# A decoder layer in a six-phase pipeline: one half of the attention exponentials moves to the head of the step

## The diff under test

On TensorE the scores of the high half (`p3_scores(..., 1)`) move to the head of `step`; on ScalarE its exponential (`p3_exp(..., 1)`) moves there too, ahead of the latent copy, the centring and the scaling. `p4_gv` on ScalarE is parted in two. On GpSimd the negative mean is computed ahead of the inverse deviation. The store of the queries becomes two stores, one for each sequence of the pair, each with its semaphore, and the loads of each sequence wait for its own. Cut to these:

```diff
@@ SyncE
-                sp.dma_start(q_scr[u].rearrange("k p q -> p k q"),
-                             qpart[u][:].rearrange("p b a q -> p (b a) q")).then_inc(q_out[u], 16)
+                for b in range(2):
+                    sp.dma_start(q_scr[u][NPART * b:NPART * (b + 1)].rearrange("k p q -> p k q"), qpart[u][:, b]).then_inc(q_out[u][b], 16)
...
-                sp.wait_ge(q_out[u], nth(n, 1))
-                sp.nop(nofuse=True)
...
                 for b in range(2):
+                    sp.wait_ge(q_out[u][b], nth(n, 1))
+                    sp.nop(nofuse=True)
@@ GpSimd, p3_rstd
+                if has(n, u, 1):
+                    pool.wait_ge(s["x1c"], done(n, u, 1))
+                pool.wait_ge(s["mv2"], done(n, u))
+                nc.gpsimd.tensor_tensor(nmean2[:], mv2[u][:, 0:1], minus1[:], ALU.mult).then_inc(s["nmean2"], 1)
                 if has(n, u, 2):
                     pool.wait_ge(s["rmat"], done(n, u, 2))
                     pool.wait_ge(s["g"], done(n, u, 2))
                 rstd(ve2[:], mv2[u][:, 1:2], rs2[u][:], "mv2", "ve2", "rs2", n, u)
-                if has(n, u, 1):
-                    pool.wait_ge(s["x1c"], done(n, u, 1))
-                nc.gpsimd.tensor_tensor(nmean2[:], mv2[u][:, 0:1], minus1[:], ALU.mult).then_inc(s["nmean2"], 1)
@@ ScalarE, step
+                if n[3] is not None:
+                    p3_exp(n[3], 1 - r, 1)
                 if n[1] is not None:
                     p1_lat(n[1], 1 - r)
                 if n[4] is not None:
                     p3_center(n[4], r)
                 if n[4] is not None:
-                    p4_gv(n[4], r)
-                if n[3] is not None:
-                    p3_exp(n[3], 1 - r, 1)
+                    p4_g(n[4], r)
+                if n[4] is not None:
+                    p4_v(n[4], r)
@@ TensorE, step
+                if n[3] is not None:
+                    p3_scores(n[3], 1 - r, 1)
                 if n[1] is not None:
                     p1_lat(n[1], 1 - r)
                 if n[4] is not None:
                     p4_gv(n[4], r)
                 if n[1] is not None:
                     p1_qc(n[1], 1 - r)
-                if n[3] is not None:
-                    p3_scores(n[3], 1 - r, 1)
```

More of the change, by code:

```diff
@@ L180, in decoder @@
         ld_c = [sem(f"s_cin{u}") for u in range(2)]
-        q_out = [sem(f"s_qout{u}") for u in range(2)]
+        q_out = [[sem(f"s_qout{u}{b}") for b in range(2)] for u in range(2)]
         q_in = [sem(f"s_qin{u}") for u in range(2)]
@@ L605, in p1_qT @@
                 if has(n, u, 2):
-                    act.wait_ge(q_out[u], nth(n - 1, 1))
+                    act.wait_ge(q_out[u][0], nth(n - 1, 1))
+                    act.wait_ge(q_out[u][1], nth(n - 1, 1))
                 nc.scalar.copy(qpart[u][:].rearrange("p b a q -> p a b q"),
@@ L640, in p3_ctx, with p4_g @@
                 nc.scalar.copy(ctxT[64:128, :], M[2][64:128, 0:P]).then_inc(s["ctx_hi"], 1)
-            def p4_gv(n, u):
+            def p4_g(n, u):
                 act.wait_ge(s["gv"], done(n, u))
@@ L648, in p4_gv, with p4_v @@
                 nc.scalar.activation(g[:], M[2][:, 0:CM], ACT.Copy, scale=rs2[u][:]).then_inc(s["g"], 1)
+            def p4_v(n, u):
+                act.wait_ge(s["gv"], done(n, u))
                 if has(n, u, 2):
@@ L731, in early @@
                 p3_center(0, 0)
-                p4_gv(0, 0)
+                p4_g(0, 0)
+                p4_v(0, 0)
                 p2_max(1, 0)
```

## What the kernel has to compute

```python
def attn(x):                       # 32 heads, 4 latent dimensions
    C_q, C_kv = x @ Wq_d + bq_d, x @ Wkv_d + bkv_d          # 12 and 4 wide
    q = (C_q @ W_qk + b_qk).reshape(b, s, 32, 4)
    attn = softmax(einsum('bqhd,bkd->bhqk', q, C_kv) / 2)
    V = (C_kv @ Wv_u + bv_u).reshape(b, s, 32, 16)
    return einsum('bhqk,bkhd->bqhd', attn, V).reshape(b, s, 512) @ Wo + bo
def xattn(x, ctx):                 # 64 positions as channels, 512 queries, 128 keys
    energy = einsum('bcn,bcm->bnm', Wq @ x, Wk @ ctx) / 8
    return Wskip @ x + einsum('bnm,bcm->bcn', softmax(energy), Wv @ ctx)
def ffn(x):
    return x @ W.T + bias + lora(x)
x = x + attn(layernorm(x))
x = x + xattn(layernorm(x), ctx)
x = x + ffn(layernorm(x))
```

## Where the time went without the edit

| what | value |
|---|---|
| time, median of 3 runs | 293.69 us (291.73 to 297.02) |
| the profiled execution's own time | 291.55 us |
| its span | 289.7 us |
| granted TensorE clock | 0.988 of full |
| PE busy | 258.9 us, 89% |
| DVE busy | 192.4 us, 66% |
| ACT busy | 145.1 us, 50% |
| POOL busy | 122.7 us, 42% |

### One profiled run, no edit

How to read it: one execution, slowest core, us unless ns; L and a number is a source line. 1 busy time by engine, 2 the same in 40 slices (tenths; PEclk the granted TensorE clock), 3 DMA queues, 4 the chain that set the end, 5 groups by cost and what they waited for, 6 DMA issues and landing times.

```text
span 289.7 us, 7772 instructions
## 1 busy us (share of the span) xinstructions
PE 258.9 (89%) x2534; PEld 159.8 (55%) x2534; DVE 192.4 (66%) x409; ACT 145.1 (50%) x350; POOL 122.7 (42%) x326
## 2 busy tenths in 40 slices
PE   6759888799999999998999989998999898989796
PEld 5323554556556474646574646565564646454554
DVE  2637717686859595968677776869595857646543
ACT  2115355574656546455647273746556464554350
POOL 2742532351726354453627180817263534322122
PEclk9996999999999999999999999999999999999999
DMA  7874522314242332425251514242433122010002
GB/s 247 319 249 125 171 61 76 121 25 156 61 128 79 104 114 69 151 63 155 44 162 40 175 26 158 53 133 75 117 91 96 48 63 82 8 47 0 36 2 72
DMA packets 30599, 29.02 MB, mean 100 GB/s; under 512 B 17040, under 2 KB 19472, under 8 KB 30576
## 3 DMA queue, kind: packets, MB, share of 16 engines
q1 hardware_dynamic: 26336, 24.00, 27.7%
q10 hardware_dynamic: 4240, 4.72, 4.8%
HBM read 22.55 MB, written 6.16 MB: 99 GB/s over the span
## 4 chain that ended last, share of the span: by engine, by line
PE 53%; issue 13%; ACT 11%; DVE 10%; DMA 4%; POOL 3%; SPq 3%; ACTq 2%; POOLq 0%; DVEq 0%
PE bank L1314 16%; PE wide L1251 6%; ACT p L631 5%; PE bank L1199 4%; PE wide L1264 4%; DVE x L900 3%; DVE st L902 3%; DMA qst<-q_scr 3%; SPq L300 2%; PE wide L1156 2%; PE bank L1079 2%; PE wide L1183 2%; PE bank L1206 2%; PE bank L1230 2%; PE bank L1220 2%
## 5 line engine op out<-in xcount | busy, mean ns | idle before, releaser
L1314 PE MATMUL bank<-weff,x2T 128*128 128x512 f32 x120 | 60.7, 607 | 0.8 <-ACT x2s L690 0.8
L393 POOL TENSOR_TENSOR ve<-mv,epsc 128x1 f32<-128x1 f32 x48 | 9.2, 191 | 109.0 <-DVE mv L907 104.3
L868 DVE TENSOR_REDUCE mx<-wide 128x16 f32<-128x1024 f32 x32 | 38.9, 1221 | 14.2 <-PE wide L1156 14.1
L631 ACT ACTIVATE p<-wide,zero 128x1024 f32<-128x1024 f32 x32 | 35.9, 1123 | 2.0 <-PE wide L1183 2.0
L659 ACT ACTIVATE ex<-wide,nmx 128x128 f32<-128x128 f32 x128 | 34.5, 375 | 1.6 <-POOL nmx L469 1.5
L1314 PEld LDWEIGHTS bank<-weff,x2T 128*128 128x128 f32 x120 | 20.1, 189 | 22.1 <-issue 19.0
L1251 PE MATMUL wide<-g,x1c 64*128 64x128 f32 x256 | 18.6, 285 | 10.7 <-ACT p L631 9.3
L395 POOL TENSOR_TENSOR rs<-ve,mhalf 128x1 f32<-128x1 f32 x48 | 26.4, 551 | 3.8
L892 DVE COPY pvs<-bank 128x512 f32<-128x512 f32 x16 | 11.1, 692 | 19.8 <-PE bank L1199 19.8
L914 DVE TENSOR_REDUCE mx<-wide 128x8 f32<-128x1024 f32 x16 | 19.6, 1225 | 6.7 <-PE wide L1251 6.7
L1251 PEld LDWEIGHTS wide<-g,x1c 64*128 64x128 f32 x256 | 15.6, 187 | 14.4 <-ACT p L631 12.6
(11 more groups left out here) (141 smaller groups left out, 503.3 us busy)
## 6 DMA issues: line engine op xcount, KB each, us to landing
qst<-q_scr SPq DMA_DIRECT2D x96, 48.0 KB
x0b<-in_x SPq DMA_DIRECT2D x16, 256.0 KB, 2.7
xT<-in_x_turned SPq DMA_DIRECT2D x15, 256.0 KB, 2.9
xin<-in_x SPq DMA_DIRECT2D x15, 256.0 KB, 2.8
out_y<-y SPq DMA_DIRECT2D x15, 256.0 KB, 2.0
q_scr<-qpart SPq DMA_DIRECT2D x16, 96.0 KB, 2.0
wo<-in_L_attn_Wo ACTq DMA_DIRECT2D x1, 1024.0 KB, 7.9
fw<-in_L_ffn_W ACTq DMA_DIRECT2D x2, 512.0 KB, 4.7
```

The costliest lines, as they stand in the source:

```text
L631: nc.scalar.activation(p0[:, cols], W[k][:], ACT.Exp, bias=zero[:], scale=float(LAT) ** -0.5).then_inc(s[f"e0_{k}"], 1)
L868: nc.vector.tensor_reduce(mx0[u][:, :, half], W[k][:].rearrange("p (b h c) -> p b h c", b=2, c=S), AX_X, ALU.max)\
L1314: ins = mm(M[3][:, 0:D], x2T[u][:, c, :], weff[:, c], start=(c == 0), stop=(c == DC - 1))
```

## Forecast, written ahead of the run

The prediction took TensorE, busy 89% of the span, to bound the kernel. It summed 293.7 + 4 (loss in steps with queries) - 2 (gain in the last four) to about 296 us, range 290 to 301.

## On the chip

The edit cost 2.0% of the run time.

| | before | after |
|---|---|---|
| time, median (lowest to highest) | 292.88 us (291.73 to 297.02, 4 runs) | 298.42 us (297.24 to 300.87, 4 runs) |
| ratio after to before, 95% interval | | 1.0195 (1.0148 to 1.0242) |
| profiled execution: time, span | 291.55, 289.7 us | 300.87, 299.1 us |
| granted TensorE clock | 0.988 | 0.977 |

The kernel became about 2% slower: 5.5 us between the medians. The profiled execution after is the longest of its four; the other three had spans of 295.4 to 296.9 us, so the two profiles must be compared stage by stage. Ratios and their intervals leave out the runs that lie over 1.5% above the fastest of their kernel (the slow state), while medians and ranges take in all runs. First the step of after that answers to the earlier trace rows: the timeline of TensorE (start us, us, instruction, and in brackets the idle time before it with its releaser).

The account below looks back on a forecast made before the run.

Parts of the forecast that it names:

- the time goes up to about 296 us: Whole kernel: 293.7 us before plus 4 minus 2 gives about 296 us, range 290 to 301; slower by over 2%: chance 0.25.
- within 2%, which got the largest chance: Whole kernel: time after the change within 2% of the time before, chance 0.63.
- the exponential's 0.81 us wait ahead of the energies: TensorE, step shown: its one large wait, 0.81 us for ScalarE's exponential of the high half, which the change aims at.
- the energies start 0.3 to 0.5 us earlier: TensorE, step shown: energies could start at about 168.1 to 168.3 instead of 168.57, winning 0.3 to 0.5 us.
- qf starts when the late query matmul ends: VectorE: qf starts at about 167.6, not 166.87; ctile ends about 170.3, so TensorE waits about 0.45 us later than before.
- a net loss of 0.35 us in each of 12 steps: Some 12 steps with queries: each loses about 0.35 us net, 4 us in all.
- storing the queries by batch gives back 0.1 us: Query stores, steps with queries: storing by batch gives back perhaps 0.1 us.
- the early negative mean is off the path: GpSimd: with the exponential moved ahead, computing the negative mean early no longer lies on the path; no size given.
- the last four steps, without queries, keep about 2 us: Last four steps: having no queries, they keep the gain, about 0.5 us each, 2 us.
- The way to the other side: If the ctile chain has more slack, some 15 steps keep 0.4 us each: about 287.5 us; faster by over 2%: chance 0.12.

## Looking back

### Why the kernel became slower, and where the prediction was off

The main cause: ScalarE's copy of the latents stands at the head of the query chain (latents, query matmul, VectorE's qf, its bf16 parts, GpSimd's ctile, TensorE's transposes), and the change put the 1.1 us exponential ahead of it. Each step of the steady stretch became 0.62 us longer (15.38 to 16.00 us). With the copy alone put back ahead of the exponential the step was 15.37 us and the time 293.1 us, 1.0009 (0.997 to 1.0048) of the kernel before: the loss was gone.

- Forecast: the time goes up to about 296 us, within 290 to 301. It was 298.4 us, a ratio of 1.0195. The direction and the range held, the range because it was 11 us wide: the loss of 5.5 us was over twice the 2.3 us forecast. Whether it is within 2%, which got the largest chance, the interval (1.0148 to 1.0242) leaves open.
- Forecast: the exponential's 0.81 us wait ahead of the energies goes. It went.
- Forecast: the energies start 0.3 to 0.5 us earlier. This step failed. From the head of the step they had started after 3.55 and 3.24 us in two consecutive steps, and after the change after 3.40 and 3.31: 0.04 us earlier on average. The forecast had the query matmul wait for the latents but let the energies start when ScalarE had g, their scaled operand, ready. g was ready (at 174.90 in one step), but TensorE, which takes its list in order, had waited 0.44 us at the query matmul that stands ahead, and reached the energies at 175.42. The forecast loss does not rest on this step, since it counted when ctile would be done.
- Forecast: qf starts when the late query matmul ends, 2.66 us later ctile is done, and TensorE waits about 0.45 us longer at its transposes. The mechanism is the one in the trace, with 2.63 us from qf to ctile. The size was 0.60 us on average: the scores behind the transposes had started 4.88 and 4.57 us after the head of the step, and then 5.45 and 5.20. The forecast was read from one step of the longer kind, where ctile had been done 0.3 us ahead of its transpose (169.53 and 169.85). In the other kind this slack was 0.1 us (185.05 and 185.16), and the loss is larger there, 0.63 us.
- Forecast: a net loss of 0.35 us in each of 12 steps. It was 0.62 us in each of 11, so this term was mis-sized: about 0.15 us because the transposes came 0.60 us later and not 0.45, and 0.1 us for a gain of the two stores that did not show. The waits that the profile names do not show the loss: they sum to 1.06 us in a step before and 1.11 in the same kind after. Over two steps at full clock, 154 matmul records each, TensorE counts as busy for 14.56 and 14.48 us before, and for 15.03 and 15.03 after. Reading starts against starts gives the true loss. The Trainium skill, Perfetto Trace Analysis, section Tensor Engine Instruction (MATMUL, LD_WEIGHTS), says that the end of a matmul is estimated and not observed. The trace is in keeping with that: the durations of TensorE's rows add up to 17.4 us in such a step of either kernel, and nearly all of the half microsecond by which the busy time grew is that the rows overlap less.
- Forecast: storing the queries by batch gives back 0.1 us. It did not show. With one store and the negative mean as before the step was 16.05 us, and one of its 11 steps had a 0.8 us wait for the loads; without that step nothing is left of the difference. The six loads stand on SyncE behind the store of the maxima (in one step of after that store was issued at 180.21, the loads from 180.77), so earlier queries would not start them much sooner.
- Forecast: the early negative mean is off the path. In the steady steps, yes. In the last step, which has neither latents nor an exponential, it shortened the wait ahead of the energies from 1.41 to 0.81 us.
- Forecast: the last four steps, without queries, keep about 2 us. They gave 1.7 us, and 0.6 of it came from the negative mean: with that and the two stores put back they gave 1.1 us.
- The way to the other side was more slack in the ctile chain than read from the one step. There was no more in that step, and less in the other kind.

The Trainium skill, Perfetto Trace Analysis, section Optimization Strategy, tells to find the gaps on the engine being optimised, see what it waits for and make that start sooner. The change did so, and the trace agrees that the gap closed (0.81 us to none). But ScalarE took up the copy of the latents only at 173.76, when the exponential (172.74 to 173.85) was nearly through, and that copy stands at the head of a chain as tight. With the latents kept first on both ScalarE and TensorE, and the exponential second, the kernel took 289.2 us, 0.990 (0.9869 to 0.9931) of before.

One part stays open. The first step behind the loop has a wait of 1.25 us ahead of the scores that need loaded queries, which the profile of before does not have; it is 0.98 us with the latents first on ScalarE, 0.49 with them first on TensorE too, 1.02 with one store and the negative mean late again, and 1.39 with the transposes behind the scores of the low half. In all six profiles it goes with the time from the start of the store of the maxima to the last issued load of queries: 2.80 us before, 3.90 after, and 3.65, 3.14, 3.70 and 4.12 us in the variants. In the last of these the six loads took no longer to issue than before (2.34 and 2.33 us) but began later. Why SyncE was later there, and whether that comes of the change, one profile of each kernel does not show; it is at most 1.6 us of the 5.5.

### What to carry to other kernels

When an operation is moved to the front on an engine that works in order, list what moves behind it and follow each of these to the next engine that needs it. Here a copy of 0.27 us with seven dependent operations behind it, up to ctile, had to go before an exponential of 1.1 us. A gain at one wait of the bottleneck engine counts only if that engine can reach the instruction earlier, so work out the start of every instruction in its list, not only when the data is ready. Read every kind of step: the slack was 0.3 us in the one read and 0.1 in the next. Compare start times between fixed marks of a step, since busy time on TensorE grew here by 0.5 us with no more work.

### What the runs showed of the hardware

The clock granted to TensorE between 22 and 37 us differed between profiled runs with the same matmuls there: 0.50 (the lower of its two levels, at which the same two matmuls took 2.04 us and not 1.10) and then 0.68 of full speed in the one of after, 0.67 and 1.00 in that of before, 0.74 and 0.82 in the one with the latents first on ScalarE. From the scores at about 21 us to the first value matmuls these three took 37.6, 35.2 and 36.1 us. The 2.4 us between the first two are almost half as much as the whole effect of the change; why the clock differed no run shows. The answers below are of before and after (stretch, its length, busy us per engine in the order PE, PEld, DVE, ACT, POOL, granted clock, DMA share, GB/s).

```profile
22.00:30.00 8.00, 7.33 (x65) 2.88 (x59) 5.87 (x11) 4.99 (x11) 1.76 (x8) 0.67 0.53 136
30.00:37.50 7.50, 6.74 (x42) 4.56 (x43) 4.59 (x9) 2.77 (x7) 4.72 (x14) 1.00 0.44 145
```

```profile
22.00:30.00 8.00, 7.66 (x40) 2.75 (x34) 5.07 (x9) 4.73 (x11) 1.72 (x7) 0.50 0.58 136
30.00:37.50 7.50, 7.01 (x61) 4.79 (x61) 4.91 (x9) 1.14 (x3) 3.18 (x8) 0.68 0.39 134
```
